# Projecting the values of two neighbouring pairs of heads in one step

### What is the reference?

```python
q, k, v = (proj(wq), proj(wk), proj(wv))       # 8 x 256 x 128 times 128 x 1024
scores = einsum('bhqd,bhkd->bhqk', q, k) * scale    # causal
probs = softmax(where(causal, scores, -inf))
out = einsum('bhqk,bhkd->bhqd', probs, v)
return out.reshape(B, S, 1024) @ wo
```

### What was edited?

One step of `values_of` now serves two neighbouring pairs, that is four heads. The 128 tokens stay in place as weights while 256 columns of `wv` pass by, where 128 passed before. The result fills a whole bank, and one copy takes it to SBUF. The step stands in every second unit. `vv` has two places for two pairs each, where it had three for one pair each, and `oT` has eleven places, where it had twelve.

```diff
-NQK, NROPE, NV, NPR, NPT, NO = 3, 2, 3, 2, 2, 12
+NQK, NROPE, NV, NPR, NPT, NO = 3, 2, 2, 2, 2, 11
...
-    put("v", i - 1, "v", i - 1)
+    if i % 2:
+        put("v", i - 1, "v", (i - 1) // 2)
...
             # VectorE
-            def values_of(p):
-                key = ("v", p)
+            def values_of(o):
+                key = ("v", o)
                 dve.wait_ge(*G.filled(key))
-                if p >= NV:
-                    dve.wait_ge(*G.filled(("o", p - NV)))
-                v.tensor_copy(vv[:, p % NV], G.bank(key)[:, 0:SEQ].rearrange("p (t d) -> p t d", t=NT))\
-                    .then_inc(*G.empties(key))
+                if o >= NV:
+                    dve.wait_ge(*G.filled(("o", 2 * (o - NV) + 1)))
+                v.tensor_copy(vv[:, o % NV], G.bank(key).rearrange("p (t d) -> p t d", t=NT)).then_inc(*G.empties(key))
...
             # TensorE
                 for t in range(NT):
-                    ins = t_.matmul(out_[:, t * P:(t + 1) * P], xT[:, b, halves[t]], wv_[L][:, c * P:(c + 1) * P],
-                                    start=True, stop=True)
+                    ins = t_.matmul(out_[:, 2 * t * P:2 * (t + 1) * P], xT[:, b, halves[t]],
+                                    wv_[L][:, c * P:(c + 2) * P], start=True, stop=True)
...
             def values(p):
-                pe.wait_ge(*G.emptied(("v", p)))
+                pe.wait_ge(*G.emptied(("v", p // 2)))
...
-                        ins = t_.matmul(out_[HD * r:HD * r + HD, at:SEQ], vv[:, p % NV, kt, HD * r:HD * r + HD],
+                        at_ = p % 2 * P + HD * r
+                        ins = t_.matmul(out_[HD * r:HD * r + HD, at:SEQ], vv[:, p // 2 % NV, kt, at_:at_ + HD],
```

More of the change, by code:

```diff
@@ L444, in build @@
         rstd = sb("rstd", [P, NLN, NT])
-        hostX = sb("hostX", [P, NQK * 512 + 2 * NROPE * 512 + (NPR + NPT) * 768 + NV * 256 + NO * 256])
+        hostX = sb("hostX", [P, NQK * 512 + 2 * NROPE * 512 + (NPR + NPT) * 768 + NV * 512 + NO * 256])
         at = 0
         views = []
-        for shape in ([NQK, 2, SEQ], [NROPE, 2, SEQ], [NROPE, 2, SEQ], [NPR, 2, 3 * P], [NPT, 2, 3 * P], [NV, NT, P],
+        for shape in ([NQK, 2, SEQ], [NROPE, 2, SEQ], [NROPE, 2, SEQ], [NPR, 2, 3 * P], [NPT, 2, 3 * P], [NV, NT, 2 * P],
                       [NO, SEQ]):
@@ L1443, in project, with values_of @@
                 ins.then_inc(*G.fills(key))
-            def values_of(p):
-                L, b, c = pair_of(p)
-                if p == 0:
+            def values_of(o):
+                L, b, c = pair_of(2 * o)
+                if o == 0:
                     pe.wait_ge(*s_values.at("w"))
-                key = ("v", p)
+                key = ("v", o)
                 out_ = take(key)
                 for t in range(NT):
-                    ins = t_.matmul(out_[:, t * P:(t + 1) * P], xT[:, b, halves[t]], wv_[L][:, c * P:(c + 1) * P],
-                                    start=True, stop=True)
+                    ins = t_.matmul(out_[:, 2 * t * P:2 * (t + 1) * P], xT[:, b, halves[t]],
+                                    wv_[L][:, c * P:(c + 2) * P], start=True, stop=True)
                 ins.then_inc(*G.fills(key))
```

### Where does the old version spend its time?

One profiled execution on the slowest core, in us unless ns is written; L12 is line 12 of the kernel. 1 busy time (PEld: TensorE's weight loads), 2 busy tenths in 40 slices (PEclk: granted clock), 3 DMA queues, 4 the chain that ended last, 5 costly groups with the idle time before them and its releaser, 6 DMA issues.

```text
span 1339.7 us, 28492 instructions
## 1 busy us (share of the span) xinstructions
PE 1145.6 (86%) x9850; PEld 839.9 (63%) x9850; DVE 858.1 (64%) x2481; ACT 734.5 (55%) x2210; POOL 567.5 (42%) x636
## 2 busy tenths in 40 slices
PE   6789999899998989999998899998999987762870
PEld 4567677576776666766776666766666665431650
DVE  4457567577677867775775777787778786442004
ACT  3545656466575665666656556665665664432320
POOL 4332332354334632463225456555546554123352
PEclk9999999699999999998999999999999999665995
DMA  9321201221112211221002222222212222301113
GB/s 254 96 79 28 80 20 32 58 78 53 33 59 55 69 41 33 77 61 60 20 2 86 53 56 72 70 55 66 77 47 74 51 81 88 103 11 47 37 49 97
DMA packets 75757, 84.05 MB, mean 63 GB/s; under 512 B 13589, under 2 KB 56772, under 8 KB 75616
## 3 DMA queue, kind: packets, MB, share of 16 engines
q1 hardware_dynamic: 71216, 73.90, 19.4%
q0 software_dynamic: 3104, 7.97, 2.0%
q10 hardware_dynamic: 1296, 0.36, 0.1%
HBM read 46.37 MB, written 18.94 MB: 49 GB/s over the span
## 4 chain that ended last, share of the span: by engine, by line
PE 57%; DVE 14%; ACT 10%; issue 9%; POOL 5%; DMA 3%; SPq 1%; POOLq 0%; ACTq 0%; DVEq 0%
PE banks L1442 7%; PE banks L1492 7%; ACT hostX L901 7%; PE banks L1593 5%; PE banks L1472 4%; PE banks L1426 4%; PE banks L1506 4%; PE banks L1469 4%; PE banks L1579 3%; PE banks L1552 2%; PE banks L1623 2%; PE banks L1481 2%; DVE nm L1158 2%; PE banks L1785 2%; PE banks L1452 2%
## 5 line engine op out<-in xcount | busy, mean ns | idle before, releaser
L780 POOL TENSOR_TENSOR hostX<-hostX,rsum 128x256 f32<-128x256 f32 (+1 forms) x256 | 206.7, 829 | 317.0 <-DVE rsum L1075 315.1
L989 ACT ACTIVATE hostP<-banks 128x512 f32<-128x512 f32 (+1 forms) x384 | 217.0, 572 | 105.1 <-PE banks L1579 70.6
L901 ACT ACTIVATE hostX<-banks,nmax 128x128 f32<-128x128 f32 (+1 forms) x512 | 208.2, 429 | 0.0
L1158 DVE TENSOR_REDUCE nm<-banks 128x2 f32<-128x512 f32 x256 | 173.5, 682 | 47.3 <-PE banks L1552 46.0
L1481 PE MATMUL banks<-ident,hostX 128*128 128x128 f32 x768 | 118.9, 275 | 5.5 <-DVE nm L1158 4.5
L1593 PE MATMUL banks<-hostP,va 128*32 128x256 f32 (+1 forms) x1536 | 105.3, 395 | 15.6 <-ACT hostP L989 14.5
L1492 PE MATMUL banks<-hostX 128*64 128x256 f32 (+1 forms) x1024 | 116.1, 349 | 2.3 <-DVE hostX L1082 1.8
L1579 PE MATMUL banks<-hostS 75*128 75x256 bf16 x512 | 104.0, 293 | 8.7 <-DMA hostS<-nmp 5.0
L901 ACT ACTIVATION_READ_ACCUMULATOR hostX<-banks,nmax 128x1 f32 x512 | 110.7, 216 | 0.0
L1426 PE MATMUL banks<-mask,identb 128*128 128x128 bf16 x768 | 86.1, 225 | 27.0 <-ACT hostX L901 25.9
L1492 PEld LDWEIGHTS banks<-hostX 128*64 128x64 f32 x1024 | 64.5, 140 | 66.9 <-issue 49.2
(11 more groups left out here) (290 smaller groups left out, 2529.8 us busy)
## 6 DMA issues: line engine op xcount, KB each, us to landing
hostX<-hostX SPq DMA_DIRECT2D x256, 64.0 KB, 2.0
hostS<-parts_d SPq DMA_DIRECT2D x48, 288.0 KB
hostS<-parts_d SPq DMA_DIRECT2D x144, 96.0 KB
parts_d<-part SPq DMA_DIRECT2D x48, 192.0 KB, 2.3
hostX<-in_m_w SPq DMA_DIRECT2D x16, 256.0 KB, 6.1
slots_d<-hostP POOLq DMA_DIRECT2D x1, 2080.0 KB, 15.6
hostS<-slots_d SPq DMA_DIRECT2D x8, 260.0 KB, 2.8
sums_d<-hostP POOLq DMA_DIRECT2D x1, 2048.0 KB, 14.6
```

What stands on the lines that cost most here:

```text
L780: ins = g.tensor_tensor(out=here, in0=here, op=ALU.mult, in1=rsum[:, p % 2, t].unsqueeze(2).to_broadcast([P, 2, hi - lo]))
L901: ins = a.activation(probs[:, p % NPR, r, lo:hi], xs[:, r, lo:hi], ACT.Exp, bias=nmax[:, p % 2, t, r:r + 1], accum_out=sums[:, p % 2, t, r ...
L989: a.activation(px[:, m % NPX, 0:width], G.bank(key)[:, 0:width], ACT.Exp)\
L1158: ins = v.tensor_reduce(nm[:, n % 2, :, h], s.rearrange("p (t n) -> p t n", t=2), AX.X, ALU.max, negate=True)
```

### How long did it take before?

| | before |
|---|---|
| median of three runs | 1339.24 us |
| the profiled execution's own time | 1341.51 us |
| span of its profile | 1339.7 us |
| TensorE matmul (PE) busy | 1145.6 us, 86% |
| TensorE weight load (PEld) busy | 839.9 us, 63% |
| VectorE (DVE) busy | 858.1 us, 64% |
| ScalarE (ACT) busy | 734.5 us, 55% |
| GpSimd (POOL) busy | 567.5 us, 42% |

### What was expected?

TensorE was taken to set the pace, with 57% of the last chain. Gains of at most 1.3 us (TensorE), 2 us (VectorE) and perhaps 1 us (banks) were summed to 4 us, giving 1335 us, 8 times in 10 between 1326 and 1344.

### Faster or slower?

The edit cost 1.1% of the run time.

The changed kernel took 1351.54 us, the median of four runs (1350.13 to 1357.47), beside 1338.97 us for the kernel before (1336.19 to 1339.37). The ratio is 1.0113, with a 95% interval from 1.007 to 1.0156: it became slower by about 1%. Ratios are taken over single runs, without one run of the kernel before (1347.22 us) that counts as slow, so they need not equal the quotient of two medians (1.0094 here).

What follows compares the result with a forecast made beforehand.

Steps and rivals of the forecast that it cites:

- sum of 4 us gained: Whole kernel: at most 1.3 us from TensorE, about 2 us from VectorE and perhaps 1 us from fewer banks.
- Two pairs cost TensorE 0.86 us instead of 0.88, and nearly all of the 1.3 us saved lies on the path: Projection of v on TensorE: two 256-column records take 0.43 us, saving 64 x 0.02 = 1.3 us at most.
- the share of the chain that lies on TensorE: Chain that ended last: 57% lies on PE, so TensorE was taken to set the pace where the change acts.
- VectorE saves 10 us, of which 2 come through: Copies of v on VectorE: 53.2 us become 43.3 us, mostly off the path; about a fifth, 2 us, comes through.
- The share of the chain, 14%: Chain that ended last: 14% lies on DVE, busy 64% of the span, so about a fifth comes through.
- Sixty-four fewer banks spare perhaps 1 us: Ring of banks: 64 fewer pass through, sparing TensorE a little waiting, perhaps 1 us.
- The twelfth place for outputs is not missed: Output places: one is freed one or two gaps after its last values, wanted some four units later; no cost.
- The strongest way to the other side, uneven work, with 1347 us: Every second unit: 0.44 us more TensorE, copy longer by 0.26 us, delaying the next values; chance of slower 0.22.
- The shifted order: Order of steps elsewhere: a shift that, with half of the 64 longer copies' 0.26 us, would give 1347 us.

### Why was the prediction wrong?

The prediction was 1335 us (1326 to 1344), a small gain; the kernel took 1351.54 us, 12.6 us more than before. The step that failed is that its sum of 4 us gained counts what the joined step saves and puts what the unevenness costs at nothing; that cost is about 12 us.

The main cause is that the change bunches the projection of v into every second unit (a unit is the work of one pair of heads; the odd ones now do the step for two pairs, the even ones have none). The kernel before with nothing changed but that, both pairs' old steps put into every second unit, took 1349.49 us (ratio 1.0097), where the runs of the kernel before beside it took 1337.16 us; the changed kernel with its work spread evenly over the units, still with 256 columns, two places for v and eleven for outputs, took 1331.99 us (ratio 0.9973, interval 0.9941 to 1.0005).

Point by point:

- *Two pairs cost TensorE 0.86 us instead of 0.88, and nearly all of the 1.3 us saved lies on the path.* The price was right (0.87 us). The second half failed: the share of the chain that lies on TensorE is an average over the span, and it was taken for every unit. In 24 of 60 even units the 0.44 us taken away did not shorten the unit at all: in 17 of them TensorE then waited longer for ScalarE's exponentials, ahead of the next scores, and in most of the others at another step. The double step lengthened most of the odd ones. The wait for exponentials ahead of odd units' scores went from 13.5 to 25.5 us. A useless product of 0.43 us put into the even units, 27 us of work in all, brought it back to 13.4 us and left the time at 1348.49 us.
- *VectorE saves 10 us, of which 2 come through.* It saves 9.3 us (53.2 to 43.9), and no gain can be seen: the kernel with bunching alone, which keeps all 128 copies, has the ratio 1.0097 and the changed one 1.0113, the same within their intervals. The share of the chain, 14%, was the wrong way to price it: nothing shows that the copies left out of the even units had been awaited, and the copy that grew from 0.415 to 0.685 us stands ahead of the copy of turned probabilities, which TensorE does wait for. With VectorE's copies alone uneven the kernel took 1345.93 us, with TensorE's products alone uneven 1348.7 us.
- *Sixty-four fewer banks spare perhaps 1 us.* No run isolated it; nothing of that size can be seen.
- *The twelfth place for outputs is not missed.* Right: the evenly spread kernel has eleven and loses nothing.
- *The strongest way to the other side, uneven work, with 1347 us.* The mechanism was named and lay near the outcome, but it was put at half of the copies' 0.26 us and given 22 chances in 100. TensorE's part, 0.44 us in each second unit, was mentioned and not priced, and the clock was left out. The shifted order, the other half of that rival, costs nothing that can be seen: with every other step of the list kept in its old place the changed kernel took 1350.21 us. That 1347 lies near the outcome is in part luck, since it prices half of one of the two parts.

How the loss divides between waits and a lower clock stays open. In 15 further runs of the kernel before, 0.01 of mean granted clock goes with about 9 us of span. The changed kernel's spans are 16.4 us longer on average than theirs (1350.9 and 1334.5 us) at a clock lower by 0.0102 (0.9268 and 0.9370), so by this fit some 10 us go with the clock and 7 are waits by themselves. Other readings give the waits more or less. The two profiled runs have nearly the same clock (0.929 and 0.927), and there TensorE's time outside its busy time alone grew by 11.8 us. With bunching alone the spans are 12.0 us longer (1347.8 and 1335.8 us) at a clock lower by only 0.003 (0.932 and 0.935), which leaves about 9 us of waits. The 95 units that ran at a clock of 0.98 or more in both profiles last 4.2 us longer together, the odd ones by 9.0, less 4.8 saved in the even ones; the other 32 units are not in this sum. That the longer wait brings the clock down is suggested by one place, where a wait of 2.04 us in the place of 1.61 us was followed by half the clock; elsewhere waits of 2.3 us were not. With the useless products the mean clock came back to 0.938 and the time did not, but they add time of their own (the even units at full clock got 6.3 us longer together), so that run does not settle the division.

### What carries over to other kernels?

In a woven schedule where a unit ends by waiting for another engine, the work between that engine's start and its result is cover. Joining two units' steps to save a fixed cost takes the cover from one unit and adds to the other, and more of the second is paid than of the first is saved (here 9.0 us and 4.8 us over the units at full clock); before joining steps, compare each unit's slack and not the average. If the joined form is wanted, split it so that each unit gets half: one half of the tokens with all 256 columns kept each unit as long as it was.

### What did the runs show of the hardware?

Four float32 products of 128 columns hold TensorE for 0.88 us and two of 256 columns for 0.87 us, though the weight loads halve (512 to 256): the loads were hidden. (A product is two records in the trace.) The copy from PSUM takes 415, 547 and 685 ns for 256, 384 and 512 numbers, so by estimate some 145 ns of a copy do not depend on its size (415 less the 270 ns that the next 256 numbers cost).

Less expected was that, in an engine that is busy 85% of the span, an idle stretch longer by 0.4 us was at one place followed by a fall to 1.2 GHz. Adding 27 us of useless matmuls left the time about where it was (1348.49 beside 1351.54 us): most of the added work filled waits, some of it showed, and the mean clock of the runs was higher (0.938 beside 0.927).
